# The rows of x read in the first layer's iterations, and the edge lists issued at the first step between two graph layers

**Profiler page.** How to read it: one execution, slowest core, us unless ns; L and a number is a source line. 1 busy time by engine, 2 the same in 40 slices (tenths; PEclk the granted TensorE clock), 3 DMA queues, 4 the chain that set the end, 5 groups by cost and what they waited for, 6 DMA issues and landing times. The chain is left out here.

```text
span 2221.3 us, 51257 instructions
## 1 busy us (share of the span) xinstructions
PE 2041.5 (92%) x13488; PEld 1891.0 (85%) x13488; DVE 1527.0 (69%) x3253; ACT 1049.9 (47%) x2627; POOL 1514.3 (68%) x1610
## 2 busy tenths in 40 slices
PE   8799999999999999999798798888899799798998
PEld 8699999999999999999798687777787687687777
DVE  7699999999999999999475454545445545454454
ACT  3588888888888888888465011111111111111111
POOL 4777777777777777776000777777777777777774
PEclk9899999999999999999899555556655755756555
DMA  9855555555555555554232233333333333333332
GB/s 350 278 156 153 156 156 156 156 156 156 156 156 156 156 156 155 156 155 128 77 103 77 79 83 83 84 82 83 82 83 83 85 81 85 84 82 84 83 83 53
DMA packets 191423, 275.64 MB, mean 124 GB/s; under 512 B 42963, under 2 KB 146950, under 8 KB 189830
## 3 DMA queue, kind: packets, MB, share of 16 engines
q0 software_dynamic: 63520, 156.47, 25.4%
q1 hardware_dynamic: 126006, 115.41, 17.7%
q10 hardware_dynamic: 1840, 3.09, 0.4%
HBM read 247.04 MB, written 27.75 MB: 124 GB/s over the span
## 5 line engine op out<-in xcount | busy, mean ns | idle before, releaser
L1454 POOL DMA_INDIRECT ga<-p_t,ia x782 | 743.0, 950 | 410.8 <-issue 211.2
L576 POOL DMA_INDIRECT ga<-a_t,ia x766 | 730.9, 954 | 236.9 <-issue 233.8
L1684 ACT COPY ga<-psum 128x512 f32<-128x512 f32 x196 | 114.6, 585 | 857.1 <-PE psum L1564 857.1
L786 PE MATMUL psum<-wm_hi,h_hi 128*128 128x256 f32 x1564 | 450.3, 288 | 0.6 <-DVE m_lo L1004 0.5
L787 PE MATMUL psum<-wm_lo,h_hi 128*128 128x256 f32 x1564 | 433.4, 277 | 0.0
L788 PE MATMUL psum<-wm_hi,h_lo 128*128 128x256 f32 x1564 | 432.9, 277 | 0.0
L1751 DVE TENSOR_TENSOR_SCAN ga<-rel,ga,psum 128x512 f32<-128x512 bf16 x196 | 250.2, 1276 | 205.9 <-PE psum L1555 199.5
L1573 PEld LDWEIGHTS psum<-bias,ga 128*128 128x128 f32 x1564 | 335.8, 315 | 0.0
L1573 PE MATMUL psum<-bias,ga 128*128 128x64 f32 x1564 | 333.3, 390 | 0.0
L1555 PE MATMUL psum<-diag,ga 128*128 128x128 f32 x782 | 201.3, 406 | 126.2 <-DMA ga<-p_t,ia 125.9
L1555 PEld LDWEIGHTS psum<-diag,ga 128*128 128x128 f32 x782 | 128.6, 202 | 210.4 <-DMA ga<-p_t,ia 190.6
(11 more groups left out here) (177 smaller groups left out, 3201.8 us busy)
## 6 DMA issues: line engine op xcount, KB each, us to landing
rel<-pen_t SPq DMA_DIRECT2D x196, 128.0 KB, 3.0
rel<-rel_t SPq DMA_DIRECT2D x192, 128.0 KB
win<-bb_t SPq DMA_DIRECT2D x384, 64.0 KB
ga<-a_t,ia POOLq DMA_INDIRECT x782
ga<-p_t,ia POOLq DMA_INDIRECT x782
bb_t<-bb_s SPq DMA_DIRECT2D x12, 1024.0 KB, 10.4
a_t<-a_s SPq DMA_DIRECT2D x12, 512.0 KB, 6.7
xa<-in_x SPq DMA_DIRECT2D x50, 64.0 KB, 1.8
```

The costliest lines, as they stand in the source:

```text
L576: pool.indirect_dma_start(ga[:, s, j, :], None, a_t, bass.IndirectOffsetOnAxis(ap=ia[:, s, j:j + 1], axis=0)).then_inc(s_g[s], 16)
L786: pe.matmul(out, h1_hi[:, q, k, here], wm2_hi[:, k, :], start=(jj == 0 and k == 0), stop=False)
L1454: pool.indirect_dma_start(gp[:, s, j, :], None, p_t, bass.IndirectOffsetOnAxis(ap=ia[:, s, j:j + 1], axis=0)).then_inc(s_g[s], 16)
```

**Starting point.**

- median of 3 runs: 2220.28 us
- the profiled execution, its own time / its span: 2223.0 us / 2221.3 us
- mean granted TensorE clock: 0.798
- busy: PE / DVE / POOL / ACT: 2041.5 (92%) / 1527.0 (69%) / 1514.3 (68%) / 1049.9 us (47%)
- chain that ended last: PE 12%, POOL 11%, issue 10%, DMA 10%

**Computes.**

```python
# layer 0
h = relu(concat(x[src], x[dst]) @ Wm1 + bm1); h = relu(h @ Wm2 + bm2)
messages = h @ Wm3 + bm3
agg = segment_sum(messages, dst) / clip(count, 1)
x0 = x + relu(concat(x, agg) @ Wn1 + bn1) @ Wn2 + bn2
z = layernorm(x + x0)
# layer 1
msgs = z[dst] @ Wd + z[src] @ Ws + edge_weight * ww + bm
agg = where(deg > 0, segment_max(msgs, dst), 0)
out = layernorm(z + relu(z @ W1a + agg @ W1b + b1) @ W2 + b2)
```

**Change tried.** The rows of x are read by SyncE straight into `z_all`, one block in each iteration of the first layer. Between the layers the transpose and the residual read them there, the block's normed rows overwrite them, and the loads of `xa` and `xr` with their buffers and waits are gone. The edge lists are issued at step 0 in place of 4. The stage between the layers handles 49 blocks in place of 50, as does the second layer's other branch, which these inputs don't take.

```diff
 def staged(eng, body, stages):
 
 
-    for j in range((NB + stages) // 2):
-        for u in range(2):
-            k = 2 * j + u
-            live = [0 <= k - s < NB for s in range(stages)]
-            if any(live):
-                body(k, u, live)
+    for k in range(NR + stages):
+        live = [0 <= k - s < NR for s in range(stages)]
+        if any(live):
+            body(k, k % 2, live)
 
 
 def parts(t):
...
         scan_t = dram("scan_t", (EP * H // D, D))
         sum_t, max_t = scan_t.rearrange("(e h) f -> e (h f)", h=H // D), scan_t[0:EP, :]
-        p_t = dram("p_t", (NP, D))
+        p_t = dram("p_t", (NR * P, D))
         w3_t = dram("w3_t", (3, EP))
...
         end_f = sb("end_f", [P, NB + 2])
         idx = sb("idx", [P, 2], I32)
         bb_s = sb("bb_s", [P, RB, Q, 2, H], F32R)
+        room = bb_s[:, :, :, :, :].rearrange("p r c a f -> p (r c a f)").bitcast(F32)
+        z_all, room = room[:, 0:NP], room[:, NP:RB * Q * 2 * H]
 
 
         s_turn, s_aggr = sem("pool_turn"), sem("dve_aggr")
-        s_w = sem("weights")
+        s_w, s_nodes = sem("weights"), sem("node_rows")
         s_bst = [sem(f"n0_bst{r}") for r in range(RB)]
         s_g = [sem(f"l0_gather{s}") for s in range(U)]
         s_mask = [sem(f"l0_mask{s}") for s in range(U)]
...
             s_row_idx, s_row, s_rowf, s_cnt, s_deg_ps, s_deg, s_end, s_hg = (
                 sem("c_" + x) for x in "row_idx row rowf cnt deg_ps deg end hg".split())
             s_coarse, s_fine = s_apart, s_pick
-            assert IT + 1 == NB
+            assert IT + 1 == NB and IT == NR
 
             def ends(i, s, ahead):
...
                     ):
                         sp.dma_start(out, in_).then_inc(s_w, 16)
 
+                def node_rows(k):
+
+                    sp.dma_start(cols(z_all, k), rows(d["x"], k)).then_inc(s_nodes, 16)
+
                 def all_of_b():
 
                     for r in range(RB):
...
                     body(0)
                     all_of_b()
                     later_weights()
+                    node_rows(0)
                     with sp.Fori(1, IT - 1) as i:
                         body(i)
+                        node_rows(i)
                     body(IT - 1)
+                    node_rows(IT - 1)
 
                 def long():
                     sp.wait_ge(s_first, 3 * U * 16)
...
                     over(sp, body, IT)
                     for q in range(2):
                         sp.wait_ge(s_st[q], TILES // 2 * 16)
+                    sp.wait_ge(s_pre, 2 * TILES)
+                    sp.wait_ge(s_u, 2 * TILES)
+                    with sp.Fori(0, NR) as k:
+                        node_rows(k)
                 for r in range(RA):
                     sp.wait_ge(s_ast[r], uses(NG, RA, r))
                 sp.wait_ge(s_bst[0], 16)
                 either(sp, short, long)
                 sp.wait_ge(s_w, 16 * 14)
+                sp.wait_ge(s_nodes, 16 * NR)
 
             @block.tensor
             def _(pe):
...
                 dve.tensor_tensor(rcp[:, :], inverse[:, :], flag[:, :], ALU.mult)
 
 
-        room = bb_s[:, :, :, :, :].rearrange("p r c a f -> p (r c a f)").bitcast(F32)
-        z_all, room = room[:, 0:NP], room[:, NP:RB * Q * 2 * H]
         zt_all = sb("zt_all", [P, NP])
 
         with ExitStack() as sx:
...
             ht = room[:, 3 * RN * P:3 * RN * P + 2 * H].rearrange("p (q f) -> p q f", q=2)
             bf = tmp("bf", [P, 2, D])
             mean = tmp("mean", [P, 2, D])
-            xa, xr = tmp("xa", [P, 2, D]), tmp("xr", [P, 2, D])
             at = room[:, 3 * RN * P + 2 * H:3 * RN * P + 4 * H].rearrange("p (q f) -> p q f", q=2)
             hn = tmp("hn", [P, 2, H])
             y1, y = tmp("y1", [P, 2, D]), tmp("y", [P, 2, D])
...
             same, pen = tmp("same1", [P, ROWS], BF16), tmp("pen", [P, ROWS], BF16)
             s_edges, s_conv, s_ended, s_turned, s_ranked, s_tables, s_stored = (
                 sem("e_" + x) for x in "edges conv ended turned ranked tables stored".split())
-            s_xa = [sem(f"n1_xa{q}") for q in range(2)]
-            s_xr = [sem(f"n1_xr{q}") for q in range(2)]
             s_pst = [sem(f"n1_pst{q}") for q in range(2)]
             (s_ht_ps, s_ht, s_m_ps, s_bf, s_agg, s_at_ps, s_at, s_h_ps, s_hn, s_u_ps, s_y1, s_y, s_st6, s_mv,
              s_sd, s_rs, s_z, s_zt_ps, s_zt, s_p_ps, s_p) = (sem("n1_" + x) for x in (
...
                 def step(k, u, live):
                     v = 1 - u
-                    if k == 4:
+                    if k == 0:
                         edge_loads()
                     if k == 30:
                         edge_stores()
-                    if live[1]:
-                        b = k - 1
-                        r = rows(d["x"], b)
-                        at_least(sp, s_at_ps, b - 1)
-                        sp.dma_start(xa[:, v, :], r).then_inc(s_xa[v], 16)
-                    if live[3]:
-                        b = k - 3
-                        r = rows(d["x"], b)
-                        at_least(sp, s_y1, b - 1)
-                        sp.dma_start(xr[:, v, :], r).then_inc(s_xr[v], 16)
                     if live[8]:
                         b = k - 8
                         r = rows(p_t, b)
...
                 staged(sp, step, 9)
                 sp.wait_ge(s_stored, 64)
                 for q in range(2):
-                    sp.wait_ge(s_pst[q], NB // 2 * 16)
+                    sp.wait_ge(s_pst[q], uses(NR, 2, q))
 
             @block.tensor
             def _(pe):
...
                     if live[2]:
                         b = k - 2
                         pe.wait_ge(s_agg, b + 1)
-                        pe.wait_ge(s_xa[u], loads(b, u))
                         at_least(pe, s_at, b)
-                        pe.transpose(bank[2][:, 0:P], xa[:, u, :], ident)
+                        pe.transpose(bank[2][:, 0:P], cols(z_all, b), ident)
                         pe.transpose(bank[2][:, P:2 * P], mean[:, u, :], ident).then_inc(s_at_ps, 1)
                     if live[3]:
                         b = k - 3
...
                         dve.tensor_scalar(bf[:, u, :], bm3[:, :], col(flag, b), None, ALU.mult).then_inc(s_bf, 1)
                     if live[5]:
                         b = k - 5
-                        dve.wait_ge(s_xr[v], loads(b, v))
                         at_least(dve, s_y, b - 1)
-                        dve.scalar_tensor_tensor(y1[:, v, :], xr[:, v, :], 2.0, bn2[:, :], ALU.mult, ALU.add).then_inc(s_y1, 1)
+                        dve.scalar_tensor_tensor(y1[:, v, :], cols(z_all, b), 2.0, bn2[:, :], ALU.mult, ALU.add).then_inc(s_y1, 1)
                     if live[2]:
                         b = k - 2
                         dve.wait_ge(s_m_ps, b + 1)
...
```

More of the change, by code:

```diff
@@ L1384, in program, with due @@
             PEEL = OLDEST + 1
-            def due(i, ago, count=NB):
+            def due(i, ago, count=NR):
                 return not isinstance(i, int) or 0 <= i - ago < count
@@ L1431, in run @@
                     iterate(eng, tiles, IT)
-                    iterate(eng, blocks, NB)
-                    for i in range(NB, NB + OLDEST):
+                    iterate(eng, blocks, NR)
+                    for i in range(NR, NR + OLDEST):
                         blocks(i)
@@ L1480, in long @@
                         pool.wait_ge(s_st[q], TILES // 2 * 16)
-                    iterate(pool, blocks, NB)
-                    for i in range(NB, NB + OLDEST):
+                    iterate(pool, blocks, NR)
+                    for i in range(NR, NR + OLDEST):
                         blocks(i)
@@ L1542, in long @@
                         sp.wait_ge(s_st[q], TILES // 2 * 16)
-                    sp.wait_ge(s_ost, NB * 16)
+                    sp.wait_ge(s_ost, NR * 16)
                 either(sp, short, long)
```

**Forecast.** The prediction took TensorE to set the pace between the layers. It summed 9.9 us for the hole and its slow clock and 2.5 us for one block to 12.4 us: 2220.3 - 12.4 = 2207.9, say 2208 us, range 2201 to 2215 us.

**Effect.** Run time stayed within half a per cent, down by 0.45%.

| | before | after |
|---|---|---|
| median of the comparison | 2222.75 us (9 runs) | 2211.84 us (9 runs) |
| ratio, 95% interval | | 0.9955 [0.9946, 0.9965] |
| profiled execution, own time / span | 2223.0 / 2221.3 us | 2208.59 / 2206.9 us |
| first layer, first to last gather in its loops | 77.9 to 1044.3 us | 79.1 to 1045.4 us |
| first transpose of the stage between the layers | 1068.4 us | 1069.4 us |

By the ratio the kernel is 0.45% faster, 10.0 us, between 7.8 and 12.0 us by the interval (the medians lie 10.9 us apart). Call the time from the first transpose of the sums to the first gather of the second layer the stage: it took 149.7 us before and takes 138.5 us after, 11.2 us less.

What follows compares the result with a forecast made beforehand.

Steps and rivals of the forecast that it cites:

- The hole: Between the layers, TensorE's 7.1 us wait, taken as waiting for xa behind the edge lists; with its slow clock 9.9 us.
- the hole and its slow clock: Stretch 1075 to 1095 us: 92 matmuls where the next 20 us hold 183, so 9.9 us, nearly all to go.
- the pipeline fills: Part of the 9.9 us between the layers said to stay after the change: a fraction of a microsecond.
- The slow clock: Between the layers, granted clock 0.74 over the 20 us, recovering late; to go with the hole, inside the 9.9 us.
- The lists first: Edge lists issued at step 0 land long before the edge arithmetic of step 12; no time of its own.
- The 50th block: Between the layers, one pipeline step fewer: 23 of 183 matmuls in 20 us, 2.5 us saved.
- The first layer: One added 64 KB load in each of 49 iterations; nothing there waits for these loads, so 0 us charged.
- a rival of 21 us: First layer: 49 loads each cost 0.43 us of issue, kernel ends at 2229 us; chance of slower 0.03.
- The second layer: Same instructions from an earlier start at clock 0.57; its clock may give back or add a few microseconds.

**Why the prediction was right, and where its sizes were off.**

The main cause, shown: between the two layers the loads of x stood in SyncE's queue behind ten loads of edge lists, and TensorE waited 7.1 us for one of them and then ran at half clock for some 5 us more. Moving x into the first layer removed that; the stage between the layers, from the first transpose of a sum to the first gather of the second layer, took 141.0 us in place of 149.7 with 50 blocks kept, 8.7 us less. Dropping the 50th block took off another 2.5 us (138.5). Two traces of what is in effect one kernel differ by 0.7 us in this stage, so each of these sizes holds to about 1 us. The 8.7 us include a second, small hole of the same kind, 0.5 us where a load of x was issued behind four stores of edge tables. No other change was clear of the scatter: of 11.2 us by the trace, the times show 10.0 us, from 7.8 to 12.0 by the interval.

That the queue is the larger part was tried by itself: with the ten lists issued by GpSimd and x still loaded by SyncE between the layers, the stage took 143.3 us, 6.4 us less than before. The other 2.3 us to 141.0 are, by the steps of that trace, mostly two waits of 1.8 and 1.5 us for loads of x that took 6.1 and 7.8 us from issue to use on busy DMA engines; that the busy engines made them late is argued from the trace and not tried by itself.

- The hole, which is TensorE's wait of 7.1 us. The prediction took it, though the profile calls it only "issue", for a wait for the load of x: the profile names such a load for VectorE's wait of 6.7 us, and SyncE issued the next load of x only behind the lists. (The two waits also end within 0.2 us of each other, at 1085.6 and 1085.8 us.) Right: with the lists moved to the front and nothing else changed, TensorE waits 7.12 us before the first transpose of x, the profile names the load of x for it, and the time did not change (2221.13 against 2221.07 us).
- Its size is the term that was mis-sized: 9.9 us forecast for the hole and its slow clock, 8.7 measured. The sum counted the matmuls missing in 20 us, 92 against 183. But those 20 us begin while the pipeline fills, and in the kernel after they hold 170: (170 - 92) / 183 x 20 = 8.5 us. The prediction named this and called it a fraction of a microsecond; it is 1.0 to 1.4 us. The size can also be read step by step: the transposes before and behind the wait were 9.6 us apart and are now 2.4, the next step took 4.3 us in place of 2.2, and the one behind it 3.0 in place of 3.4, 8.9 us together. Outside these 20 us the prediction missed a second hole of 0.5 us, where a load of x was issued behind four stores of edge tables (a step of 3.3 us in place of 2.85). The 0.7 us by which 8.9 + 0.5 exceeds 8.7 is within the scatter of the first steps and of the end of the stage.
- The slow clock. Right that it goes with the hole: the granted clock of the 20 us from 1075 went from 0.74 to 0.99. It was 1.7 us net. The clock read 0.50 in the five microseconds after the 7.1 us wait, and stayed at 1.00 through waits of 1.8 and 1.5 us in the run where GpSimd issued the lists. The Trainium skill, page "TensorE: Matmul & The Clock Gate", section "What's actually happening", says that an idle array falls to the half clock; the trace with the long wait agrees, by the 0.50.
- The lists first. The prediction gave this part no time of its own, and it has none: with x still loaded in the stage the lists at the front gave a ratio of 1.0 [0.9991, 1.001], and with x from the first layer they may come 6 us later without measurable harm (139.3 against 138.5 us of stage, ratio to before 0.9948).
- The 50th block, which holds padding alone. 2.5 us forecast from its 23 matmuls, 2.5 us measured by putting it back. It fits that TensorE is busy all the time there (20.0 of 20 us) and that a step of the pipeline takes 2.56 us; that forecast and measurement agree to a tenth is luck, as the stage scatters by 0.7 us.
- The first layer. The 49 added loads were charged 0, against a rival of 21 us. From its first to its last gather in the loops the layer takes 966.3 us after and 966.4 before. The start of that loop is 1.2 us later in the profile after, but that is ahead of the first added load (96.8 us), and in two other runs with an unchanged first layer it lay at 78.3 and 79.3 us: scatter.
- The second layer. Said to be unchanged but for its clock, which was to give back or add a few microseconds. Its gathers are unchanged: 980.1 us from first to last, before and after. The clock differed in the tail behind them. The profiled execution after is 14.4 us shorter than that of before, more than the stage gives, mostly because what took its last 18.9 us took 23.2 us there: TensorE's clock was about 1.00 in the matmuls of one tail and 0.50 in the other. Whoever had read the gain from two spans would have had it 3 to 4 us too large.

Summed with the measured terms, 8.7 + 2.5 = 11.2 us would have given 2209.1 us from the 2220.28 us of the first three runs. The 2208 us forecast lies 3.8 us under the 2211.84 us measured: 1.2 us are the hole by the stage's length, and most of the rest is that the kernel before itself came out at 2222.75 us with nine runs.

**What to carry to other kernels.**

Keep a small load that an engine waits for from being issued behind large ones in the same queue. A sign of this is that two engines stop waiting at the same moment, just after the DMA engines were busy. Move the small load ahead of its need, into a stage whose queue has room: putting the large loads first gained nothing here, and giving them another queue gained 6.4 of the 8.7 us. To size a hole, compare the distance of the steps around it with the distance of the same steps elsewhere; a fixed stretch that starts in the filling of a pipeline counts too much. The step under which an instruction is written says nothing on when it runs if its queue has no wait ahead of it: the lists "at step 4" were issued at the very start of the stage once the loads of x were gone.

**What the runs showed of the hardware that was not expected.**

The second layer's gathers ran at one pace in all seven traces, though TensorE's granted clock differed. The lines of the gathers (ns min/median/max, first and last start) of the kernel before:

```profile
L1454 POOL DMA_INDIRECT ga<-p_t,ia x782: 938/944/1182, 1218.0 to 2198.1; - x196
```

and of the kernel after:

```profile
L1449 POOL DMA_INDIRECT ga<-p_t,ia x782: 940/944/1192, 1207.9 to 2188.0; - x196
```

Both take 980.1 us for 782 gathers, 1.25 us each, and the five kernels of the experiments 979.7 to 982.3 us, though the granted clock of 1900 to 2100 us was 0.59 in the kernel before and 0.51 in the kernel after. What comes behind the last gather did differ with the clock:

```profile
2195.00:2200.00 5.00, 2.85 (x22) 2.34 (x21) 2.99 (x12) 0.73 (x2) 0.00 (x0) 1.00 0.04 13
```

is the tail of the kernel after, and

```profile
2205.00:2210.00 5.00, 5.00 (x26) 4.94 (x25) 2.97 (x11) 1.15 (x3) 0.00 (x0) 0.50 0.00 0
```

that of the kernel before. In all five experiments the time from the last gather to the end was 22 to 23 us, with a clock of 0.50 in this tail. Why the clock was up in the one tail was not tried. The two tails differ by 4.3 us, and the nine times of the kernel after spread over 8.4 us (2206.85 to 2215.23); that the one explains much of the other is an argument, not shown.
